# Key products of a decoder's cross attention, computed in three float32r passes from split contexts and a split weight

### What does this kernel compute?

```python
# x: (16, 56, 128), ctx: (16, 1500, 128), all float32; 16 heads of 8
x = x + mamba2(layernorm(x))
Q = (layernorm(x) @ wq.T + bq).reshape(16, 56, 16, 8).transpose(0, 2, 1, 3)
K = (ctx @ wk.T + bk).reshape(16, 1500, 16, 8).transpose(0, 2, 1, 3)
V = (ctx @ wv.T + bv).reshape(16, 1500, 16, 8).transpose(0, 2, 1, 3)
att = softmax(where(mask == 0, -1e-9, Q @ K^T / sqrt(8)))
x = x + (att @ V -> (16, 56, 128)) @ wo.T + bo
x = x + attention_and_experts(layernorm(x))
```

### What does the change do?

From batch 3 on, GpSimd writes each piece of the contexts as a high float32r part and a low one (the rest), in two pairs of new tiles, and once splits the key weight in the same way. A key product is then three float32r matmuls into one bank: high weight by high contexts, low weight by high contexts, high weight by low contexts; the product of the two low parts is left out. The semaphore of the loads becomes two per buffer: one for the first two pieces, one for the third. GpSimd splits the first two pieces at the end of an iteration and the third at the start of the next, ahead of the fold.

```diff
@@ -192,6 +192,9 @@
         k_hi = [sb(f"k_hi{i}", [D, CTX], F32R, context) for i in range(2)]
         k_lo = [sb(f"k_lo{i}", [D, CTX], F32R, context) for i in range(2)]
         k_f = [sb(f"k_f{i}", [D, KB], where=context) for i in range(2)]
+        c_hi = [sb(f"c_hi{i}", [D, KB], F32R, context) for i in range(2)]
+        c_lo = [sb(f"c_lo{i}", [D, KB], F32R, context) for i in range(2)]
+        wk_hi, wk_lo = (sb(n, [128, D], F32R, context) for n in ("wk_hi", "wk_lo"))
         k_stack = [sb("k_stack0", [STK, NG, CTX], F32R, context), None]
         v_sb = [sb("v0", [CK, NC, VC], where=context), None]
 
@@ -281,7 +284,8 @@
         ld_i = sem("ld_i")
         ld_x, ld_c, ld_w, ld_m, ld_s, ld_f, ld_13 = (
             sem(n) for n in ("ld_x", "ld_c", "ld_w", "ld_m", "ld_s", "ld_f", "ld_13"))
-        ctx_in = [sem(f"ctx_in{i}") for i in range(2)]
+        ctx_in = [[sem(f"ctx_in{i}_{n}") for n in range(2)] for i in range(2)]
+        c_split = sem("c_split")
         stacked = [sem(f"stacked{i}") for i in range(2)]
         k_ps, k_f_done, k_hi_done, k_lo_done = sem("k_ps"), sem("k_f_done"), sem("k_hi_done"), sem("k_lo_done")
         v_ps, v_done = sem("v_ps"), sem("v_done")
@@ -298,7 +302,7 @@
             da_exp dt_ident diag in_ps tap conv z_ps z_done bc_done xc_ps x_done g_ps decay_ps decay m_half m_first m_second
             y_ps yg sq o_ps ss_ps w_outn a_exp d_ident x1 xn_mid xn_rest u2_ps u2 q_f q_lo qa_ps qa bq
             x2_ps bias_ps bias bias_row bias_all x_biased x_added squares ss_done rn f_pad f_ps f_t fq_ps fq fk_ps fk fv_ps fv k_blk_even k_blk_odd
-            fs_ps fmax fsub fexp ft_ps fpt fpv_ps frec fo_tok fot_ps fo fo_ps h1 r2_ps r2 r2_hi r2_lo w_hi w_lo lg_ps top gap gexp gates
+            fs_ps fmax fsub fexp ft_ps fpt fpv_ps frec fo_tok fot_ps fo fo_ps r2_ps r2 r2_hi r2_lo w_hi w_lo lg_ps top gap gexp gates
             ab_ps silu hid w2_ps w2_read v_blk_const p_pad""".split()}
         q_in = [sem(f"q_in{i}") for i in range(3)]
         ones_in = sem("ones_in")
@@ -389,9 +393,9 @@
 
             return ms if last_values(b) else max_bank(b.plus(3), 0)
 
-        def key_buffer(b, n):
-
-            return k_f[(NKB * b.parity + n) % 2]
+        def key_buffer(b, n, t=k_f):
+
+            return t[(NKB * b.parity + n) % 2]
 
         def row_bank(b, n):
 
@@ -425,7 +429,7 @@
                     used = b.plus(-2).count(NKB, n + 1) if b.reg is not None or b.k >= 2 else 0
                     wait(sp, v_ps, in_register(sp, used))
                     sp.dma_start(ctx_sb[b.parity][:, n * KB:(n + 1) * KB],
-                                 ctx_t[:, bass.ds(b.count(CTX, n * KB), KB)]).then_inc(ctx_in[b.parity], 16)
+                                 ctx_t[:, bass.ds(b.count(CTX, n * KB), KB)]).then_inc(ctx_in[b.parity][n // 2], 16)
 
             def stack_keys(b):
 
@@ -495,7 +499,12 @@
 
             def key_product(b, n):
 
-                wait(pe, ctx_in[b.parity], b.buffer_count(16 * NKB))
+                early_batch = b.reg is None and b.k < 3
+                if early_batch:
+                    wait(pe, ctx_in[b.parity][n // 2], b.buffer_count(16 * (2 - n // 2)))
+                else:
+                    pe.wait_ge(sig["w_outn"], MH + 2)
+                    wait(pe, c_split, b.plus(-3).count(2 * NKB, 2 * n + 2))
                 if n == 0:
                     if b.reg is None and b.k == 1:
                         wait(pe, v_done, NKB)
@@ -504,7 +513,13 @@
                         wait(pe, v_done, b.plus(-1).count(NKB))
                 else:
                     wait(pe, k_f_done, b.count(NKB, n))
-                mm(ms[:, 0:KB], wk_t, ctx_sb[b.parity][:, n * KB:(n + 1) * KB]).then_inc(k_ps, 1)
+                if early_batch:
+                    mm(ms[:, 0:KB], wk_t, ctx_sb[b.parity][:, n * KB:(n + 1) * KB]).then_inc(k_ps, 1)
+                    return
+                hi, lo = (key_buffer(b, n, t)[:, :] for t in (c_hi, c_lo))
+                mm(ms[:, 0:KB], wk_hi[:, :], hi, stop=False)
+                mm(ms[:, 0:KB], wk_lo[:, :], hi, start=False, stop=False)
+                mm(ms[:, 0:KB], wk_hi[:, :], lo, start=False).then_inc(k_ps, 1)
 
             def value_product(b, n):
 
@@ -1737,6 +1752,17 @@
                 .then_inc(sig["half_heads"], 1)
             po.wait_ge(sig["half_heads"], 1)
 
+            def split_context(b, n):
+
+                part, first = ctx_sb[b.parity][:, n * KB:(n + 1) * KB], b.plus(-3)
+                hi, lo = (key_buffer(b, n, t)[:, :] for t in (c_hi, c_lo))
+                wait(po, ctx_in[b.parity][n // 2], b.buffer_count(16 * (2 - n // 2)))
+                wait(po, k_ps, b.count(NKB, n - 1))
+                po.tensor_tensor(hi, part, ones[:, 0:1].broadcast_to([D, KB]), ALU.mult).then_inc(c_split, 1)
+                wait(po, c_split, first.count(2 * NKB, 2 * n + 1))
+                po.tensor_tensor(lo, part, hi.bitcast(F32), ALU.subtract).then_inc(c_split, 1)
+                wait(po, c_split, first.count(2 * NKB, 2 * n + 2))
+
             def split_keys(b, n):
 
                 c = slice(n * KB, (n + 1) * KB)
@@ -1856,6 +1882,8 @@
                 po.wait_ge(sig["k_blk_even"], j + 1)
 
             def iteration(i, masked):
+                if i.plus(2).within(B) and not (i.reg is None and i.k == 0):
+                    split_context(i.plus(2), 2)
                 if i.plus(-1).within(B):
                     fold(i.plus(-1))
                 if i.reg is None and i.k == B - 1:
@@ -1891,6 +1919,9 @@
                     stack_queries(i.plus(1))
                     if masked:
                         spread_neg(i.plus(1))
+                if i.plus(3).within(B):
+                    for n in range(2):
+                        split_context(i.plus(3), n)
 
             def cross_attention(masked):
                 if masked:
@@ -1901,6 +1932,13 @@
                         wait_query_parts(po, i)
                     spread_neg(Batch(None, 0))
                 pipeline(po, lambda i: iteration(i, masked))
+
+            po.wait_ge(ld_w, 16)
+            po.wait_ge(sig["const"], 1)
+            po.tensor_tensor(wk_hi[:, :], wk_t, ones[:, :], ALU.mult).then_inc(sig["w_outn"], 1)
+            po.wait_ge(sig["w_outn"], MH + 1)
+            po.tensor_tensor(wk_lo[:, :], wk_t, wk_hi[:, :].bitcast(F32), ALU.subtract).then_inc(sig["w_outn"], 1)
+            po.wait_ge(sig["w_outn"], MH + 2)
 
             by_mask(po, cross_attention)
```

### What did one profiled run look like?

How to read it: one execution, slowest core, us unless ns; L and a number is a source line. 1 busy time by engine, 2 the same in 40 slices (tenths; PEclk the granted TensorE clock), 3 DMA queues, 4 the chain that set the end, 5 groups by cost and what they waited for, 6 DMA issues and landing times.

```text
span 583.9 us, 15944 instructions
## 1 busy us (share of the span) xinstructions
PE 540.1 (92%) x6034; PEld 431.5 (74%) x6034; DVE 378.5 (65%) x761; ACT 329.3 (56%) x468; POOL 227.0 (39%) x195
## 2 busy tenths in 40 slices
PE   7885979899999999999999999999998788699996
PEld 7364857777777877878878778778786555599996
DVE  4963566576666676766666766667754677575654
ACT  1652036676666766666666766666665466534421
POOL 7494166253462453543633625436122224400000
PEclk9897568999999999999999999999997998799999
DMA  8335282548366375473573763845700210000001
GB/s 236 107 73 102 67 180 63 141 98 185 92 141 156 76 171 139 106 175 104 124 172 84 162 142 89 175 107 106 160 2 1 75 74 1 1 1 2 0 2 32
DMA packets 23583, 57.32 MB, mean 98 GB/s; under 512 B 7414, under 2 KB 16631, under 8 KB 23284
## 3 DMA queue, kind: packets, MB, share of 16 engines
q1 hardware_dynamic: 23540, 56.77, 41.5%
HBM read 18.03 MB, written 0.46 MB: 32 GB/s over the span
## 4 chain that ended last, share of the span: by engine, by line
PE 79%; DMA 7%; DVE 7%; ACT 4%; issue 2%; POOL 0%; SPq 0%; DVEq 0%; ACTq 0%; POOLq 0%
PE st L493 25%; PE mx L493 18%; PE ms L493 18%; PE pv L493 16%; DMA ctx<-in_ctx_t 7%; DVE part_max L1138 1%; DVE s_max L1225 1%; DMA x_sb<-in_x 1%; PE mx L866 1%; DVE s_rel L1231 0%; DVE ffn L995 0%; DVE stats L985 0%; DVE ffn L1275 0%; DVE xn L995 0%; ACT w_hi L1651 0%
## 5 line engine op out<-in xcount | busy, mean ns | idle before, releaser
L1138 DVE TENSOR_REDUCE part_max<-mx 128x1 f32<-128x500 f32 x329 | 221.2, 678 | 113.9 <-PE mx L493 113.9
L1446 ACT ACTIVATE p<-st 125x896 f32<-125x896 f32 x192 | 176.0, 917 | 88.3 <-PE st L493 85.6
L493 PE MATMUL mx<-k_hi,q_blk 128*128 128x500 f32 x329 | 161.8, 494 | 5.1 <-DVE q_blk L1119 3.7
L493 PEld LDWEIGHTS st<-q_stack,k_stack 97*125 97x125 f32 x768 | 112.9, 192 | 18.8 <-issue 12.4
L493 PE MATMUL st<-q_stack,k_stack 97*125 97x224 f32 x768 | 120.1, 279 | 0.6 <-ACT q_stack L1439 0.6
L493 PE MATMUL pv<-p,v 125*32 125x112 f32 x3072 | 94.7, 263 | 1.4 <-ACT p L1446 1.4
L493 PEld LDWEIGHTS pv<-p,v 125*32 125x32 f32 x3072 | 70.9, 110 | 22.4 <-issue 17.9
L493 PEld LDWEIGHTS mx<-k_hi,q_blk 128*128 128x128 f32 x329 | 64.6, 197 | 30.7 <-DVE part_max L1138 17.6
L1744 POOL TENSOR_TENSOR k_hi<-k_f,ones 128x500 fp32r<-128x500 f32 x48 | 49.0, 1020 | 62.2 <-ACT k_f L1428 61.9
L1747 POOL TENSOR_TENSOR k_lo<-k_f,k_hi 128x500 fp32r<-128x500 f32 x48 | 61.6, 1283 | 3.8
L1791 POOL TENSOR_TENSOR u_col<-u_mask 128x112 f32<-128x112 f32 x16 | 6.7, 420 | 129.2 <-DVE u_mask L1178 124.8
(11 more groups left out here) (231 smaller groups left out, 617.3 us busy)
## 6 DMA issues: line engine op xcount, KB each, us to landing
k_stack<-k_hi SPq DMA_DIRECT2D x128, 187.5 KB, 4.7
ctx<-in_ctx_t SPq DMA_DIRECT2D x48, 250.0 KB, 2.7
k_stack<-k_lo SPq DMA_DIRECT2D x64, 187.5 KB, 4.7
w<-in_w SPq DMA_DIRECT2D x1, 2048.0 KB, 8.1
fw<-in_fw SPq DMA_DIRECT2D x1, 1029.0 KB, 11.8
xw<-in_xw SPq DMA_DIRECT2D x1, 516.0 KB, 4.0
mw<-in_mw SPq DMA_DIRECT2D x1, 450.5 KB, 4.9
x_sb<-in_x SPq DMA_DIRECT2D x1, 448.0 KB, 4.3
```

Source lines behind the costliest of these rows:

```text
L493: return pe.matmul(o, lhs, rhs, start=start, stop=stop, skip_group_check=True)
L1138: dv.tensor_reduce(part, scores, AX, ALU.max).then_inc(mx_read, 1)
L1446: ac.activation(split(p_sb[s % PB][:, :]), st[s % 2][0:CK, :, 0:HALF], ACT.Exp) \
```

### How long did it take before?

| | |
|---|---|
| time, median of 3 runs | 585.98 us |
| the profiled execution | 585.74 us, span 583.9 us, mean granted TensorE clock 0.946 |
| busy share: PE / PEld / DVE / ACT / POOL | 92% / 74% / 65% / 56% / 39% |
| chain that ended last, by engine | PE 79%, DMA 7%, DVE 7%, ACT 4%, issue 2% |
| 180 to 220 us: PE / DVE / ACT / POOL busy, clock | 39.41 / 27.53 / 26.92 / 19.81 us of 40, 1.00 |
| one batch in the middle, from fold (205.84) to fold (228.97) | 23.1 us |
| key products (two matmul records each) | x96, 50.4 us; idle before them 7.1 us, of it 6.2 for a context load |
| reduction of a unit of row maxima on VectorE | 0.68 us each |

### What was predicted before the run?

TensorE, about 98% busy in the middle of the run, was taken to set the time in the pipelined cross attention. 586.0 - 5.9 (products) - 8.3 (wait) = 571.8 us, taken as 572.5, range 567 to 580.

### Faster or slower?

Run time went down by 2.5%.

After the change the kernel takes 566.51 us (median of 4 runs, 565.78 to 569.02), the kernel before beside it 583.38 us (median of 4 runs, 580.11 to 587.45). The ratio is 0.9749 with a 95% interval of 0.9704 to 0.9794: faster by 2.5%. The profiled execution took 565.97 us with a span of 564.1 us.

A forecast was written before the change was run, and what follows sets the result against it.

The forecast's parts named there:

- The shorter product: Cross attention on TensorE: three float32r matmuls (0.69 us) replace 0.84 us, at least 0.15 us off 39 products: 5.9 us.
- The wait: A batch's first key product on TensorE no longer waits for the third context piece: 0.64 us per batch, 13 times, 8.3 us.
- 7.2 us more per batch: GpSimd's context splits, about 2.4 us per piece with gaps, fit into its 7.54 us idle before the fold.
- The third split: On GpSimd, it delays the fold and first key split by some 2 us; later key splits, waiting for ScalarE, catch up.
- The feared case: GpSimd's queue late every batch: first product waits 1.5 us, 13 batches cost 19.5 us, about 600 us; slower by over 1%: 0.04.
- a wait on the splits: Part of the removed TensorE wait may return as a wait for GpSimd's split, so 572.5 us instead of 571.8.

### Why was the prediction right, and where its terms were off?

**The main cause.** The kernel became faster because TensorE, which works through one long ordered queue during the cross attention, lost two things from it: a wait for the third piece of contexts once per batch, and 0.16 us of each of 39 key products, which three float32r matmuls now compute in place of one float32 product. Over the 13 batches concerned the trace shows 302.31 us before and 286.56 us after, 15.75 us less. A batch in the middle went from 23.13 to 22.04 us. The relaxed wait by itself, with no contexts split and the old float32 product, took it to 22.51 us, so the wait is worth 0.62 us and the products the other 0.47 us, which is 0.16 us for each of three. In the other order, the shorter products with the old wait kept took a batch to 22.71 us, 0.42 us less, and the relaxed wait then brought 0.66 us. Over all 13 batches the relaxed wait alone gave 9.68 us, and the shorter products on top of it 6.07 us; 1.64 us of the 9.68 come from two slow loads in the profile of before, of which more below. As whole kernels, the one with only the shorter products took 575.17 us and the one with only the relaxed wait 575.26 us, where the kernel before took 580.96 us, and the one with both 566.51 us.

**The shorter product: right.** The forecast was that three float32r matmuls of 0.23 us replace 0.84 us, at least 0.15 us saved each. The chain now shows 0.67 or 0.68 us for three, and with the wait relaxed in both kernels the shorter products gained 0.156 us each. The Trainium skill, "FP8 and Floating Point Precision", section "TensorE Precision Notes", says that true float32 takes four passes through the array, the products of high and low parts. The traces agree roughly: 0.84 us is 3.7 times the 0.23 us of one float32r matmul, and two of them add 0.46 us. But doing three passes as matmuls of their own saved 0.16 us and not a quarter of 0.84, which would be 0.21.

**The wait: right, and its total too small.** The forecast took a batch in the middle, where TensorE idled 0.38 us and the product behind the wait took 1.10 instead of 0.84 us, and counted 13 x 0.64 = 8.3 us. The middle batches gained 0.62 us with the relaxed wait alone. In the profile of before, the two batches at the ends cost more. The first went from 24.27 to 22.50 us, since its first product waited 1.51 us for a load that took 4.02 us there instead of 2.77, and the last from 23.66 to 22.55 us, behind a load of 3.34 us. 1.77 + 11 x 0.62 + 1.11 is 9.7 us. The term that was mis-sized is the multiplication of one batch by 13. But this isn't a fixed cost of the ends: in the kernel with only the shorter products, where the same wait is kept, these loads took 2.80 and 2.7 us, TensorE waited 0.29 us for the first, and the two batches took 22.56 and 22.71 us, as in the middle. The slow loads belong to the profiled execution; what made them slow is open.

**GpSimd: right that it costs nothing; the fold slipped further than forecast.** The forecast said that 7.2 us more per batch fit into its idle time, with the splits ready about 1 us ahead of the products; the first was ready 1.0 us ahead. With all splits done but a float32 product multiplied, each batch took 22.51 us, the same as without any context split. The third split was to delay the fold and the first key split by some 2 us, and the later key splits were to catch up. The fold starts at 220.99 where its input was finished at 217.23 (216.85 + 0.38), 3.8 us late; before, it started within 0.1 us of its input. Counted from VectorE's masking of the finished values, which each batch has once (u_mask, at 216.85 after and 205.38 before), the first key split starts 4.5 us later instead of 2.4, the second 7.0 instead of 6.1, and the third 9.6 instead of 9.8. In the batches on either side the fold starts 4.1 to 4.2 us late and the splits 0.4 us later than here. So the first key split slipped by 2 to 2.5 us and the third had caught up to within 0.2 us; only the fold's delay was forecast too small. None of it reached TensorE. The feared case, a queue of GpSimd that is late in every batch, did not occur.

**The total.** The forecast was 572.5 us, counted from 585.98, with a range from 567; the measured 566.51 us lies just under its low end. The kernel before itself came out lower in its later runs: beside the changed kernel its median was 583.38 us, and the measured ratio of 0.9749 applied to 585.98 gives 571.3 us, 1.2 us from the forecast. For the 13 batches the terms forecast 5.9 + 8.3 = 14.2 us and the traces show 15.75, and the 1.5 us between them are nearly all the two slow loads. The forecast had also taken back 0.7 us for a wait on the splits that did not occur. By the medians the gain is 16.9 us, against 13.5 forecast. The rest of that difference can't be assigned, since the time ahead of the loop varies by more. In the changed kernel, in the one with only the shorter products, in the one with all splits beside the float32 product, and in the one with two float32r matmuls per product, the code ahead of the cross attention is the same, and yet the first u_mask row, near the start of the loop, stands at 106.66, 109.39, 108.03 and 111.45 us. The early one has a granted clock of 1.00 from 80 to 100 us, the late one 0.82. The profiled before has 0.81 there, so its span of 583.9 us against 564.1 overstates what the change did.

### What carries over to other kernels?

Where one engine works through an ordered queue at full occupation, price a change by what each instruction adds to the chain (0.84 us for a float32 product of 500 columns, 0.23 us per float32r pass), not by its recorded duration, and check whether the change also alters what the first instruction of a group waits for: here that was worth more than the arithmetic (0.62 against 0.47 us per batch). Before multiplying a wait by the number of rounds, read the first and the last round as well, and the same rounds in a second profile: one load took 4.02 us in one profile and 2.80 us in another. An engine with idle time can take such work for nothing as long as its results are ready before the ordered queue comes to them, even if one of its own jobs slips by about 4 us.

### What did the runs show of the hardware?

**One instruction of VectorE in the loop waits for GpSimd's splits.** VectorE's multiplication of u_col by inv, both in SBUF, took 274 to 277 ns in the kernel before and in the one with only the wait relaxed. In the profile of the changed kernel 12 of the 13 from 120 to 400 us fell beside a context split and took 0.72 to 1.03 us; the thirteenth, with no split beside it, took 0.28 us. One of the 12, in the timelines of DVE and POOL after, 124 to 128 us:

```profile
125.57 1.03 DVE L1200 TENSOR_TENSOR o_all<-u_col,inv 128x112 f32 x1 [0.16 <-DVE inv L1198]
...
125.45 1.02 POOL L1761 TENSOR_TENSOR c_hi<-ctx,ones 128x500 fp32r<-128x500 f32 x1 [2.69 <-DMA ctx<-in_ctx_t]
```

The split began first and ended at 126.47; the multiplication, issued at 125.57, ended at 126.60, 0.13 us behind it. All 12 ended 0.13 or 0.14 us behind the end of a split that had begun before them. Where the multiplication began first, at 128.83 us in the profile of the kernel with the shorter products and the old wait, with a split from 129.03 on, it took its usual 0.28 us. VectorE's busy time grew from 378.6 to 385.3 us when the splits were added beside the float32 product, and this multiplication makes up 6.4 us of the 6.7. The reductions of the row maxima, which read one operand from PSUM, stayed at 0.68 us in every kernel, and they are what TensorE waits for. The Trainium skill, "SBUF — State Buffer", section "Who interferes with whom", says that VectorE and GpSimd share one pair of ports, that an instruction of VectorE with two SBUF inputs contends for it with one of GpSimd that reads SBUF, and that the earlier one holds it for its whole length while the other waits. These rows agree.

**The end of the half-speed stretch moves between executions.** The granted clock is 0.50, the level of 1.2 GHz, from 60 to 75 us in the profiles of before and after, and 1.00 (2.4 GHz) in the middle of the loop. TensorE was busy for 3.95 us of 70 to 75 us in both. In the profile of before the clock was 0.84 on average from 80 to 85 us, where TensorE was busy for 2.61 us, and 0.50 again from 85 to 90; in that of after it was 1.00 from 80 us on, with TensorE busy for 3.07 us of 80 to 85. Kernels with the same code up to that place reached the first u_mask row up to 4.8 us apart, and of the kernel with only the wait relaxed one execution took 569.26 us and three others 574.92 to 575.62 us. What decides it was not tried.
